# Value projection of batch 1 moved into the prologue, Gram products and two query halves moved to other units

**Profiler page.** The page is one execution under the profiler, slowest core; times in us unless marked ns, Lnnn a source line. Parts: engine busy times, 40 slices in busy tenths (PEclk is TensorE's granted clock), DMA queues, the critical chain, the costliest instruction groups (busy, mean ns, idle before and its releaser), DMA issues.

```text
span 227.3 us, 4251 instructions; the slowest of 8 cores (223.6 to 227.3 us)
## 1 busy us (share of the span) xinstructions
PE 199.4 (88%) x1573; PEld 135.3 (60%) x1574; DVE 144.4 (64%) x327; ACT 121.9 (54%) x261; POOL 62.4 (27%) x76
## 2 busy tenths in 40 slices
PE   7896595599999799899999999999998989999990
PEld 2552491476754344564467856459666755999870
DVE  3696368346776966888873598885495440258345
ACT  2246135324888887785554647567564688203110
POOL 2147417707366865550100000100000110012003
PEclk9999678576999999999699999999999999999998
DMA  6949968120018959749600000000000001000102
GB/s 103 277 116 125 240 133 131 13 71 1 1 44 130 221 89 116 82 73 150 107 1 3 0 2 4 0 4 0 1 3 1 3 0 49 0 0 4 46 0 92
DMA packets 16088, 13.86 MB, mean 61 GB/s; under 512 B 3666, under 2 KB 14867, under 8 KB 16003
## 3 DMA queue, kind: packets, MB, share of 16 engines
q1 hardware_dynamic: 15588, 12.09, 30.3%
q0 software_dynamic: 480, 1.51, 3.0%
HBM read 6.12 MB, written 1.05 MB: 32 GB/s over the span
## 4 chain that ended last, share of the span: by engine, by line
PE 63%; DVE 14%; DMA 8%; ACT 5%; issue 4%; SPq 2%; POOL 1%; DVEq 0%; ACTq 0%
PE work L1058 25%; PE ps_o L1058 13%; PE ps_s L1058 11%; PE ps_m L1058 11%; DVE mx L798 5%; DMA ks<-parts 5%; ACT pr L569 3%; DMA trig<-sinT 3%; PE work L1176 1%; DVE x L875 1%; ACT parts L562 1%; DVE xraw L926 1%; POOL rstd L523 1%; SPq L377 1%; DVE bn L860 1%
## 5 line engine op out<-in xcount | busy, mean ns | idle before, releaser
L798 DVE TENSOR_REDUCE mx<-ps_m 128x1 f32<-128x512 f32 x128 | 85.7, 687 | 44.4 <-PE ps_m L1058 43.1
L569 ACT ACTIVATE pr<-ps_s 128x512 f32<-128x512 f32 x128 | 74.7, 599 | 43.0 <-PE ps_s L1058 41.9
L1058 PE MATMUL ps_m<-ks,qs 96*128 96x512 bf16 x128 | 52.5, 411 | 12.3 <-DMA ks<-parts 9.2
L1058 PE MATMUL ps_s<-qs,ks 98*128 98x256 bf16 x256 | 50.7, 282 | 3.7 <-ACT pr L569 3.3
L523 POOL TENSOR_TENSOR rstd<-ve,mhalf 128x1 f32<-128x1 f32 x16 | 8.5, 550 | 113.6 <-DVE ve L870 113.6
L1058 PEld LDWEIGHTS ps_s<-qs,ks 98*128 98x128 bf16 x256 | 18.2, 100 | 24.2 <-ACT pr L569 11.7
L1058 PE MATMUL ps_o<-pr,vs 128*17 128x256 f32 x512 | 30.7, 380 | 0.0
L1058 PE MATMUL work<-xt,wqkv 128*128 128x512 f32 (+1 forms) x60 | 26.3, 503 | 2.0 <-ACT xt L562 1.4
L1058 PEld LDWEIGHTS ps_m<-ks,qs 96*128 96x128 bf16 x128 | 13.2, 103 | 20.7 <-issue 9.9
L1058 PEld LDWEIGHTS ps_o<-pr,vs 128*17 128x17 f32 x512 | 13.4, 97 | 14.3 <-issue 4.8
L1058 PE MATMUL work<-x1T,wenc 128*128 128x256 f32 x96 | 17.3, 307 | 0.0
(11 more groups left out here) (134 smaller groups left out, 250.7 us busy)
## 6 DMA issues: line engine op xcount, KB each, us to landing
ks<-parts SPq DMA_DIRECT2D x22, 128.0 KB, 4.9
qs<-parts SPq DMA_DIRECT2D x12, 128.0 KB, 5.0
qs<-parts SPq DMA_DIRECT2D x21, 64.0 KB, 2.7
xraw<-xT SPq DMA_DIRECT2D x4, 256.0 KB, 5.0
x<-x SPq DMA_DIRECT2D x1, 1024.0 KB, 7.6
out<-x SPq DMA_DIRECT2D x4, 256.0 KB, 2.2
turning<-wup SPq DMA_DIRECT2D x1, 520.0 KB
x<-encT POOLq DMA_DIRECT2D x1, 512.0 KB, 7.7
```

The costliest lines, as they stand in the source:

```text
L569: nc.scalar.activation(pr[:, i % PR_RING, k % 2, 2 * (k // 2):2 * (k // 2) + 2, :], ps_s[:, k % 2, :, :], ACT.Exp, scale=float(HD) ** -0.5 ...
L798: nc.vector.tensor_reduce(mx[:, h // HC, k % 2, h % HC:h % HC + 1], ps_m[:, k % 2, :], AX_X, ALU.max).then_inc(mx_st, 1)
L1058: return nc.tensor.matmul(dst, lhsT, rhs, start=first, stop=last, skip_group_check=True)
```

**Timings so far.**

- device time, median of 3: 229.43 us (228.99 to 229.44)
- span of the profiled execution: 227.3 us
- TensorE (PE) busy: 199.4 us, 88%
- VectorE (DVE) busy: 144.4 us, 64%
- ScalarE (ACT) busy: 121.9 us, 54%
- GpSimd (POOL) busy: 62.4 us, 27%

**Reference program.**

```
def layer(x):                                   # x: 16 x 512 x 256, float32
    q, k, v = x @ wq.T, x @ wk.T, x @ wv.T      # 16 heads of 16; q and k are rotated (RoPE)
    att = softmax(q k^T / 4)
    x = layernorm(x + (att v) @ wo.T)
    h_n = relu(x @ W_enc[n] + b_enc[n])         # 8 autoencoders
    recon_n = h_n @ W_dec[n] + b_dec[n]
    n* = argmin_n mean((recon_n - x)^2)         # one adapter for each sequence
    mid = relu(x @ W_down[n*] + b_down[n*])
    return layernorm(x + x @ W_base + b_base + mid @ W_up[n*] + b_up[n*])
```

**Patch.** The value projection of batch 1 runs whole in the prologue, after projection 3 and ahead of the warming matmuls, its second half of tokens first; ScalarE copies it out ahead of its loop. The low part of `wv`, which VectorE formed at the end of its prologue, is formed by GpSimd between its two groups of stacking transfers; that of `wo` stays on VectorE with a semaphore of its own. Projections 4 and 5 go from units 3 and 6 to 0 and 3, the Gram products from unit 16 to 9, and with them the decoder's bias product from 20 to 13. The units at which ScalarE reads the Gram products (22) and the second query halves (15 and 19) stay. The banks of the steps between are dealt out anew by the order of the steps.

```diff
--- before.py
+++ after.py
@@ -83,9 +83,9 @@
 
 
 
-QK_AT = (-4, -3, -2, -1, 3, 6, 22, 34, 42, 53)
-V_AT = ((3, 0), (25, 26))
-GRAM_AT = 16
+QK_AT = (-6, -5, -4, -3, 0, 3, 22, 34, 42, 53)
+V_AT = ((-1, -2), (25, 26))
+GRAM_AT = 9
 
 GRAM_READ, CONSTS_AT = 22, 44
 RESIDUAL_AT = 48
@@ -320,7 +320,8 @@
         zero_st = sem("zero_st")
         xlo_st = [sem(f"xlo_st{b}") for b in range(B)]
         wlo_st = sem("wlo_st")
-        wvolo_st = sem("wvolo_st")
+        wvlo_st = sem("wvlo_st")
+        wolo_st = sem("wolo_st")
         wbase_st = sem("wbase_st")
 
 
@@ -532,8 +533,11 @@
             for k, (w, whole) in enumerate(((wq, wq_raw), (wk, wk_raw))):
                 pool.wait_ge(wqkhi_st, k + 1)
                 low(w[:, LO, :, tok(1)], whole[:, :, tok(1)], w[:, HI, :, tok(1)], wqklo_st)
-            for m, rows in POOL_ROWS.items():
-                stack(pool, m, rows, pool_stack_in)
+            stack(pool, 0, POOL_ROWS[0], pool_stack_in)
+
+            pool.wait_ge(whi_st, 1)
+            low(wv[:, LO], wv_raw, wv[:, HI], wvlo_st)
+            stack(pool, 1, POOL_ROWS[1], pool_stack_in)
             load_raw(pool, 3, encT)
             load_raw(pool, 4, decT)
             add_identity()
@@ -696,6 +700,8 @@
             for piece in range(3):
                 store_qk(3, piece)
             middle_part(2)
+            for j in (1, 0):
+                store_v(0, j)
             for u in range(END):
                 if 0 <= u // UNITS - LAG < SLOTS:
                     exp(u // UNITS - LAG, u % UNITS)
@@ -704,7 +710,7 @@
                         store_o(g)
                 for b in range(B):
                     for j in range(2):
-                        if u == V_AT[b][j] + PIECES["v"]:
+                        if b and u == V_AT[b][j] + PIECES["v"]:
                             store_v(b, j)
                 if u == GRAM_READ:
                     store_gram()
@@ -999,11 +1005,9 @@
             turn(2, 3)
             low_part(1)
             leave(2)
-            for k in range(2):
-                w, whole = RAW[k]
-                dve.wait_ge(whi_st, k + 1)
-                nc.vector.tensor_tensor(w[:, LO], whole, w[:, HI].bitcast(F32),
-                                        ALU.subtract).then_inc(wvolo_st, 1)
+            dve.wait_ge(whi_st, 2)
+            nc.vector.tensor_tensor(wo[:, LO], wo_raw, wo[:, HI].bitcast(F32),
+                                    ALU.subtract).then_inc(wolo_st, 1)
             for u in range(END):
                 if u < UNITS * SLOTS:
                     maximum(u // UNITS, u % UNITS)
@@ -1155,7 +1159,7 @@
                 step = ("v", b, j)
                 ps = begin(step, piece)
                 if not (b or piece):
-                    pe.wait_ge(wvolo_st, 1)
+                    pe.wait_ge(wvlo_st, 1)
                 if b and not piece:
                     for c in range(EC):
                         pe.wait_ge(xlo_st[b], c + 1)
@@ -1202,6 +1206,7 @@
                 pe.wait_ge(o_st, 4 * (2 * b + j + 1))
                 if not (b or j or t):
 
+                    pe.wait_ge(wolo_st, 1)
                     pe.wait_ge(wlo_st, len(RAW) - 2)
                 for g in range(H // GROUP):
                     ins = nc.tensor.transpose(ps[:, tok(g)], oT[:, g, tok(t)], idn[:, :])
```

**Effect.** Run time went down by 1.0%.

The kernel after takes 226.76 us (median of 4 runs, 225.81 to 227.94) beside 229.21 us for the kernel before on the same chip: a ratio of 0.990, 95% interval 0.9863 to 0.9937, 2.45 us less by the medians. The predicted 225.7 us is 1.1 us lower than measured; the range holds the time.

What follows compares the result with a forecast made beforehand. Where the change acts, a chain through ScalarE was taken to set the time, not TensorE or VectorE alone. The terms summed as 229.4 - 2.1 - 1.6 = 225.7 us, range 223.3 to 228.2 us.

Steps and rivals of the forecast that it cites:

- the keys earlier by 2.1 us: Unit 16's wait for stacked keys: projection 3's high part starts 2.1 us sooner on ScalarE, unit 16 at about 40.5 us.
- The term that was sized too low: the Gram products: Units 16 to 23: without Gram pieces and bias product VectorE sets the pace; would save 3.1 us, only 1.6 us counted.
- The discount for the clock: TensorE leaves its wait at half clock, reaches unit 22 earlier, perhaps still so; hence 1.6 of 3.1 us counted.
- The strongest way to the other side: Units 22 to 30: halved clock lasts, costing 5.6 us against 5.2 gained, ending near 229.9 us; chance of slower 0.06.

**Why the prediction was right in direction and too low by 1.1 us.**

**What made the kernel faster.** The Gram and bias products left the units in which they set the pace. With the rest of the change but the Gram products still at unit 16 the kernel took 228.80 us beside 228.77 us before (ratio 1.0001, 0.9974 to 1.0028); with them at unit 9 as well it took 226.76 us beside 229.21 us (0.990, 0.9863 to 0.9937). Leaving out their work in the kernel before, with nothing moved, gave 226.94 us beside 228.77 us (0.9928, 0.989 to 0.9966). In the trace the stretch from unit 16 to the first scores went from 8.36 us (mean of the cores) to 6.03 us, and to 6.31 us where only their work was removed. At units 9 to 13 the same products run while the keys for unit 16 are still on their way. What then sets the pace of units 16 to 23 is VectorE's row of maxima, about 0.69 us each.

**The step that failed: the keys earlier by 2.1 us.** The prediction said that ScalarE's high part of projection 3 would start 2.1 us sooner, and unit 16 with it, at about 40.5 us. The first half holds: from 32.23 to 30.19 us on average, set by the decoder weights' landing as forecast. The second does not: unit 16's transposes came at 42.20 us instead of 42.91. The keys' low part was ready 2.0 us sooner, but its issue began only 0.85 us sooner (36.06 after 36.91), because SyncE, the engine that issues the transfers, was still issuing three small transfers of constants and then the other five pieces of the stack. In the kernel before, the low part was ready at 35.99 us and its issue began at 36.91, so the queue was a second path, as long as that of the data, that the sum left out. ScalarE's rows didn't show it, and the chain of the kernel before showed only its last issues; SyncE's own timeline did: on the core that was read it was through with the constants at 33.07 us, 0.2 us behind the end of the high part. And with the value projection moved and the Gram products left, unit 16 came only 0.2 us sooner. With the constants issued ahead of all stacking as well, that kernel took 228.31 us beside 229.36 us (0.9951, 0.9928 to 0.9975), whereas the constants early in the kernel before gave 0.9985 (0.9962 to 1.0008). By these two the value projection's move is worth about 0.3% once SyncE is free of the constants, which is not shown, as the intervals just overlap; without that it is worth nothing that was measured.

The Trainium skill, "DMA: Bandwidth & Descriptors", section "Issuing engines are not separate DMA queues", says that all engines' transfers run on the same 16 DMA engines, and that issuing from several of them saves only the sequencer's issue time, "usually small relative to the DMA itself". The trace here agrees on one transfer (0.6 us of issue, 5.8 us to landing); the eight issues in a row ahead of it, 29.71 to 36.06 us, took 6.35 us, longer than the landing.

**The term that was sized too low: the Gram products.** The prediction put their full worth at 3.1 us and counted 1.6. The traces give 2.3 us in the stretch from unit 16 to the first scores. It bounded units 16 to 23 by 6.3 us of VectorE's work, close to the measured 6.03 us from the transposes on. Measured in the same way, the kernel before took 8.36 us on the mean core and 8.79 on the one that was read, the slowest; two cores, with the clock back at 0.92 and 1.00 from 45 to 50 us, took 7.5. That is part of why 3.1 was too much. The discount for the clock was too large: from the first scores to the first value sum the kernel after took 10.18 us and the kernel before 9.90, 0.3 us given back where 1.5 was set aside. Where only the products' work was left out it took 10.60 us, 0.7 us given back.

**The strongest way to the other side** was that the halved clock would last through the denser units from 22 on, costing 5.6 us and ending near 229.9 us (its terms add up to 229.8). The clock did fall lower: 0.50 to 0.52 on all cores from 45 to 50 us, where the kernel before had 0.64 to 1.00. But it rose soon after TensorE got its dense units (0.84 to 1.00 from 50 to 55 us), while before five cores still showed 0.66 to 0.70 there. Up to the first value sum the cost was 0.3 us more than before, not 5.6. The Trainium skill, "TensorE: Matmul & The Clock Gate", section "HAM oscillation — how this bites in real kernels", tells of TensorE starting at the lower clock behind each wait for a transfer. The traces agree: in the kernel before, unit 16 of the core that was read ran at 0.50 behind a wait of 4.55 us for the keys; in the kernel after, core 0 was at 0.50 from 38 us on, behind a wait of 3.3 us for the constants.

**The sum.** Forecast were 2.1 us for the value projection and 1.6 us for the Gram products, together 3.7. Measured were about 0 for the value projection by the run of it without the Gram products' move, and 1.0% or some 2.3 us for the rest. One term was too high and the other too low, so it is in part luck that the sum came within 1.1 us.

**What stays open.** The Gram products' move without the value projection's wasn't tried. The three banks are dealt out by the order of the steps, and with projections 4 and 5 still behind the value projection in the loop, the Gram products at unit 9 might wait for a bank that ScalarE empties late; no run shows it. So the value projection's move may have made room for the other without being worth anything itself. The bias product at unit 13 waits up to 3.3 us for the constants, and on one core of eight unit 16 waited for it and not for the keys; what it costs was not tested apart from SyncE's issuing. Nor was it tested by itself that GpSimd forms the low part of `wv`.

**What to carry to other kernels.**

Before counting a gain on the path to a transfer, look at the queue that issues it: the timeline of the issuing engine says whether it is idle when the data would now be ready. Small transfers that can go early belong in its idle time, not ahead of an awaited one; a transfer's bytes say little of its issue (32 bytes took 0.28 to 1.98 us). And work whose place is free should go to units that already wait for something else. Here eight units with no slack took 2.3 us less without it.

**What the runs showed of the hardware that was not expected.**

- SyncE needed 0.28 to 1.98 us to issue a transfer of 8 integers near 31 us (eight cores of each of the five kernels with the constants late; 1.90 us on core 0 after, 0.87 on core 2 before), and 0.6 us for most 128 KB pieces of the stack (one took 1.31 us, core 2 before). Issued near 8 us, ahead of all stacking, the same small transfer took 0.33 to 0.52 us on all 24 cores. What makes it longer later was not tested.
- With 25 warming products on TensorE ahead of units 13 and 16, the full clock outlasted the wait on all eight cores, fell afterwards on seven, and stayed on one. With the same program, the clock's course from 45 us on differs from core to core, and the core that kept it had the shortest span, 219.5 us.
- Removing or moving TensorE work can lower its clock: from 45 to 50 us it was 0.64 to 1.00 in the kernel before and 0.50 to 0.52 on all eight cores both when the Gram products had moved and when their work was left out, and the units there were still faster.
